# Layer norms of the attention stage moved from VectorE to GpSimd, with the side work one unit later

## The chip, the cores and the metric

The kernel runs on one core of a Trainium2 chip. The metric is the device time of one execution in microseconds (us). The engines are TensorE (PE in the profile, its weight loads PEld), VectorE (DVE), ScalarE (ACT), GpSimd (POOL) and SyncE (SP, which issues DMAs). Each has its own queue and works through it in order; they wait for each other on semaphores.

## The reference

A macaron block on x of shape 8 x 512 x 256, all float32:

```python
x = x + 0.5 * ffn(layernorm(x))      # mixture of experts: 4 groups x 2 experts
x = x + attn(layernorm(x))           # 16 heads of 16, windows of 128 tokens, stride 64
x = x + 0.5 * ffn(layernorm(x))      # the same weights again

# attn, per batch and head, for each of 7 windows:
scores = q @ k.T * scale + pos_bias
ow     = softmax(scores) @ v
# summed into the tokens, divided by how often a token was covered; then ctx @ Wo + bo
# ffn, per token: the best group by sigmoid(x @ macro_w), both of its experts,
# weights normalised;  out = sum_e w_e * (silu(x @ gate_e) * (x @ up_e)) @ down_e
```

## The kernel before

The program has three stages: the first feed-forward (to about 540 us of the span), the attention over 8 batches (547 to 1079 us), and the second feed-forward. The change touches the attention alone.

**Units.** A batch is 7 windows x 4 groups of heads = 28 units (`UNITS`, `u` = 0 to 27; `NQ` = 4 units make a window). Every engine has a function `batch(b, par, first_, last)` that goes over the 28 units. In unit u:

- PE does the scores of unit u+2 (`scores`, line 1098), the transposes of the probabilities of unit u (`turn`, line 925 from w_all), and probabilities times values of unit u-1 (`values`, line 1125).
- DVE adds the bias of unit u+2 and finds the maxima (`biased`, line 1571), and copies the transposed probabilities out of PSUM (`copy_pt`, line 1590). This copy marks a unit in the trace, and "copy u" below is its start in unit u.
- ACT takes the exponentials (line 880).

So every unit is a ring PE, DVE, ACT, PE, with two units of lead for the scores.

**Window work.** After the last unit of window n, DVE inverts the row sums (`inverse`, line 1597, at u % 4 = 0), POOL spreads them over the head's columns (`expand`, line 654), ACT copies the unnormalised result (`copy_values`, line 871, at u % 4 = 2), PE turns the factors (`factors`, line 1136, at u % 4 = 3), DVE multiplies (`weigh`, line 1604, in the next unit with u % 4 = 0), and POOL adds the window into the batch (`accumulate`, line 640).

**Side work.** The table `SIDE` says in which unit the other work of the batches is put: the preparation of the next batch b+1 (stats, norm, turn_prep, then the projections k, q, v), and the output projection and routing of batch b-1 (o, add, r_stats, r_norm, turn_route, logits, pick, choose, rank, place, scatter). `SIDE_LAST` is the table of the last batch, which prepares no other. An engine does what it knows of a step at the end of the unit under which the step stands; ACT does it two units later. Two layer norms are made in every ordinary batch. For the next batch: statistics on DVE (line 1285), mean and reciprocal root on POOL (`norm`, lines 662 to 670, eight small operations of which the last is a power), and the subtraction and multiplication on DVE (`normalise`, line 1264, steps norm0 and norm1, two tiles of 128 x 256 each), which write `xa`; PE then transposes `xa` (`turn_prep`) and projects. For the routing of the batch before: the same with r_stats, r_norm, r_norm0, r_norm1 and turn_route.

POOL has nothing that ties it to a unit but its waits: it does expand and accumulate at u % 4 = 0 ahead of the side steps of that unit, and after `place` it issues four scatters (line 579). The batches 1 to 6 run in a hardware loop of three rounds with two batches each. The batch numbers here start at 0: batch 3 begins at copy 746.41 us.

Of the kernel before, what the change touches and what calls it, by code (L numbers as in the profile page):

```python
# [7 lines left out]
ALU = mybir.AluOpType  # L8
# [4 lines left out]
B, S, D = 8, 512, 256  # L13
T = B * S
NT = T // P
TB = S // P
DC = D // P
# [14 lines left out]
NQ = H // HQ  # L32
# [24 lines left out]
OPEN = 1  # L57
# [11 lines left out]
def macaron_kernel(nc, x_in, Wq, bq, Wk, bk, Wv, bv, Wo, bo, pos_bias, macro_w, micro_w, gate_w, up_w, down_w, out):  # L69
    ctx = ExitStack()  # L70
    with ctx:
# [236 lines left out]
        def flat(v):  # L308
# [3 lines left out]

        SIDE = {0: ("stats0", "stats1", "norm"),
                2: ("norm0",),
                3: ("norm1",),
                4: ("turn_prep", "copy_prep"),
                5: ("k0", "high_k0", "residual"),
                6: ("k1", "high_k1", "low_k0"),  # L320
                7: ("q0", "high_q0", "low_k1"),
                8: ("q1", "high_q1", "low_q0"),
                9: ("o0", "low_q1"),
                10: ("o1", "add0"),
                11: ("o2", "add1", "r_stats0"),
                12: ("o3", "add2", "r_stats1"),
                13: ("v0", "copy_v0", "add3", "r_stats2"),
                14: ("v1", "copy_v1", "r_stats3", "r_norm"),
                15: ("v2", "copy_v2"),
                16: ("v3", "copy_v3", "r_norm0"),  # L330
                17: ("r_norm1",),
                18: ("turn_route", "copy_route"),
                19: ("logits0",),
                20: ("logits1", "exp_logits"),
                21: ("pick0",),
                22: ("pick1", "choose0"),
                23: ("choose1",),
                24: ("rank",),
                25: ("rank_base", "place", "scatter")}

        SIDE_LAST = {5: ("residual",),
                     6: ("o0",),
                     7: ("o1", "add0"),
                     8: ("o2", "add1", "r_stats0"),
                     9: ("o3", "add2", "r_stats1"),
                     10: ("add3", "r_stats2"),
                     11: ("r_stats3", "r_norm"),
                     13: ("r_norm0",),
                     14: ("r_norm1",),
                     15: ("turn_route", "copy_route"),  # L350
                     16: ("logits0",),
                     17: ("logits1", "exp_logits"),
                     18: ("pick0",),
                     19: ("pick1", "choose0"),
                     20: ("choose1",),
                     21: ("rank",),
                     22: ("rank_base", "place", "scatter")}
        PREP = ("stats0", "stats1", "norm", "norm0", "norm1", "turn_prep", "copy_prep", "k0", "k1", "high_k0",
                "high_k1", "low_k0", "low_k1", "q0", "q1", "high_q0", "high_q1", "low_q0", "low_q1", "v0", "v1", "v2", "v3",
                "copy_v0", "copy_v1", "copy_v2", "copy_v3")  # L360

# [186 lines left out]
        def _(pool):  # L548
# [108 lines left out]
            def norm(k, mean, rstd):  # L657
# [13 lines left out]
                assert step.n == P_NORM_STEPS  # L671
                pool.sem_inc(rstd_ready, 1)

            def choose(a):

                step = Chain(pool, p_route_step, a * P_ROUTE_STEPS)
                pool.wait_ge(oh_made, a + 1)
                pool.sem_inc(piece_open, 1)
                step(pool.tensor_copy(seen[:, 0], seen[:, TB]))
                for t in range(TB):  # L680
                    i = pool.tensor_tensor(seen[:, t + 1], seen[:, t], oh[:, t], ALU.add)
                    if t < TB - 1:
# [28 lines left out]
            def batch(b, par, first_, last):  # L711
                parts = step = None
                for u in range(UNITS):
# [17 lines left out]
                    for s in steps(u, first_, last):  # L731
                        if s == "norm":
                            norm(prep_use(b + 1), mean_b[:], ln_t[:, 4, :])
                        if s == "residual":
                            bias_residual(b - 1)
                        if s == "r_norm":
                            tok = token_no[:, bass.ds((b - 1) * TB, TB)] if type(b) is not int else token_no[:, (b - 1) * TB:b * TB]
                            norm(route_use(b - 1), stage[:, :, C_MEAN], stage[:, :, C_RSTD])
                            pool.tensor_copy(stage_i[:, :, C_TOK], tok).then_inc(tok_put, 1)
                        if s == "choose0":  # L740
                            parts = choose(b - 1)
                        if s in ("choose0", "choose1"):
# [177 lines left out]
        def _(pe):  # L920
# [220 lines left out]
            def batch(b, par, first_, last):  # L1141
                for u in range(UNITS):
# [5 lines left out]
                        values(b, par, u - 1, first_)  # L1148
                    elif not first_:
                        values(b - 1, 1 - par, UNITS - 1, False)  # L1150
                    if u % NQ == 3:
                        if u > NQ:
                            factors(b, par, u // NQ - 1)
                        elif not first_:
# [75 lines left out]
        def _(dve):  # L1230
# [382 lines left out]
            def batch(b, par, first_, last):  # L1613
                step = None
                for u in range(UNITS):
# [3 lines left out]
                    copy_pt(b, u, first_ and u < 2)  # L1619
                    n = u // NQ - 1  # L1620
                    if u % NQ == 0:
                        if n >= 1:
                            weigh(b, par, n - 1, first_ and n - 1 < 2)
                        elif not first_:
                            weigh(b - 1, 1 - par, NWIN - 1 + n)
                        if n >= 0:
                            inverse(b, par, n, first_ and n == 0)
                        elif not first_:
                            inverse(b - 1, 1 - par, NWIN - 1)
                    for s in steps(u, first_, last):  # L1630
                        if s == "stats0":
                            dve.wait_ge(xb_loaded, (b + 2) * 16)
                        if s in ("stats0", "stats1"):
                            for t in range(2):
                                tile_stats(prep_use(b + 1), xb, int(s[-1]) * 2 + t)
                        if s in ("norm0", "norm1"):
                            normalise(prep_use(b + 1), xb, mean_b[:], ln_t[:, 4, :], int(s[-1]))
                        if s in ("r_norm0", "r_norm1"):
                            norm_route(route_use(b - 1), stage, int(s[-1]))
                        if s in ("r_stats0", "r_stats1", "r_stats2", "r_stats3"):  # L1640
                            t = int(s[-1])
                            dve.wait_ge(res_ready, b * TB + (t + 1 - TB) + OPEN)
# [22 lines left out]
            biased(0, 0, True)  # L1665
            biased(0, 1, True)
            two_by_two(dve, batch)
            weigh(B - 1, 1, NWIN - 2)
            inverse(B - 1, 1, NWIN - 1)
            weigh(B - 1, 1, NWIN - 1)  # L1670
            for t in range(TB):
# [33 lines left out]
```

## Time and profile before

| | us |
|---|---|
| median of 3 runs | 1471.35 (1468.63 to 1472.25) |
| the profiled execution, its time | 1468.63 |
| its span, first to last instruction | 1466.9 |
| PE busy over the span | 1191.6 (81%) |
| DVE busy | 880.0 (60%) |
| ACT busy | 649.8 (44%) |
| POOL busy | 345.0 (24%) |
| mean granted TensorE clock | 0.933 |

A line of the timeline gives the start and the duration in us, the engine, the line of the kernel, the operation, output<-input by their names, the shapes and the count; in brackets stands how long the engine sat idle before it and what ended that. `w_all` is one large SBUF tensor that many of the attention's tiles share (probabilities, biased scores, row sums, the loaded batch), `stage` holds the batch whose output is routed, `bank` is PSUM, and `xa` the normalised rows.

### The profile page before, as it was taken

The numbers are of one execution on the slowest core, as the hardware profiler recorded it, in microseconds if no ns is written. First come the engines' busy times: TensorE is split into PE (matmuls) and PEld (weight loads), VectorE is DVE, ScalarE is ACT, GpSimd is POOL, SyncE is SP. The second block draws the span as 40 slices with busy tenths as digits, with TensorE's granted clock in tenths as the row PEclk, the third lists the DMA queues.
The fourth block names the chain that finished last, engine by engine and source line by source line (L and its number), as shares of the span: only waits on it lengthen the run. The fifth ranks groups of instructions, "written<-read, shape, count | busy, mean of one in ns | idle before, by whom it ended". The sixth has DMA issues, their size and how long they took to land.

```text
span 1466.9 us, 32780 instructions
## 1 busy us (share of the span) xinstructions
PE 1191.6 (81%) x8327; PEld 785.8 (54%) x8328; DVE 880.0 (60%) x3515; ACT 649.8 (44%) x2354; POOL 345.0 (24%) x576
## 2 busy tenths in 40 slices
PE   4423499999999458898989888898854999999996
PEld 4312266666666325564646565655542666666664
DVE  5698644444444627887868786878853444444442
ACT  1105322222222128877868776868731222222221
POOL 3312211111111301325243433334342011111111
PEclk9999999999999769998979898989875999999998
DMA  9700352100000243241413132323034121000000
GB/s 300 253 15 29 123 212 58 36 14 14 14 14 14 86 93 85 55 95 45 95 48 93 57 84 63 78 77 72 21 144 159 56 60 36 14 14 14 14 14 15
DMA packets 64029, 102.19 MB, mean 70 GB/s; under 512 B 8816, under 2 KB 42736, under 8 KB 63152
## 3 DMA queue, kind: packets, MB, share of 16 engines
q1 hardware_dynamic: 57104, 82.14, 19.4%
q0 software_dynamic: 6816, 18.81, 3.6%
q8 instruction: 43, 0.70, 0.2%
q14 instruction: 66, 0.54, 0.1%
HBM read 58.26 MB, written 36.36 MB: 65 GB/s over the span
## 4 chain that ended last, share of the span: by engine, by line
PE 58%; DVE 11%; issue 7%; ACT 7%; POOL 5%; DMA 2%; DVEq 0%; POOLq 0%; SPq 0%; ACTq 0%
PE bank L974 26%; PE bank L992 9%; PE bank L925 8%; PE bank L1064 4%; ACT w_all L880 4%; PE bank L1125 3%; DVE w_all L1571 3%; PE bank L1085 2%; PE bank L1072 2%; DVE hb L1400 2%; PE bank L1098 2%; POOL sorted_rows L579 2%; ACT sl L791 2%; PE bank L1136 1%; DVE w_all L1590 1%
## 5 line engine op out<-in xcount | busy, mean ns | idle before, releaser
L880 ACT ACTIVATE w_all<-w_all 128x128 f32<-128x128 f32 x896 | 348.2, 390 | 123.2 <-DVE w_all L1571 121.2
L974 PE MATMUL bank<-w_all,xt 128*128 x1680 | 389.5, 382 | 10.3 <-DVE xt L1412 3.5
L974 PEld LDWEIGHTS bank<-w_all,xt 128*128 128x128 f16 x1680 | 164.9, 98 | 194.3 <-issue 34.1
L1571 DVE CUSTOM_DVE_ANT_0 w_all<-bank,w_all 128x128 f32<-128x128 f32 x896 | 206.0, 286 | 101.0 <-PE bank L1098 79.5
L1400 DVE SCALAR_TENSOR_TENSOR hb<-bank,ew,sl 128x512 f32<-128x512 f32 x140 | 105.2, 751 | 204.9 <-ACT sl L791 204.9
L992 PE MATMUL bank<-w_all,ht 128*128 x1680 | 206.2, 273 | 1.2 <-DVE yt L1425 1.2
L791 ACT ACTIVATE sl<-bank,back 128x512 f32<-128x512 f32 x140 | 95.9, 685 | 236.3 <-PE bank L974 236.3
L992 PEld LDWEIGHTS bank<-w_all,ht 128*128 128x128 f16 x1680 | 164.2, 98 | 19.3 <-issue 1.7
L880 ACT ACTIVATION_READ_ACCUMULATOR w_all<-w_all 128x1 f32 x896 | 167.8, 187 | 0.0
L925 PE MATMUL bank<-ident,w_all 128*128 128x128 f32 x896 | 154.1, 299 | 14.0 <-ACT w_all L880 8.8
L1590 DVE COPY w_all<-bank 128x512 f32<-128x512 f32 x224 | 153.9, 687 | 6.1 <-PE bank L925 6.1
L795 ACT ACTIVATE xt<-bank 128x256 f16<-128x256 f32 x70 | 26.9, 384 | 246.7 <-PE bank L925 246.7
L925 PEld LDWEIGHTS bank<-ident,w_all 128*128 128x128 f32 x896 | 115.4, 154 | 34.2 <-ACT w_all L880 25.1
L1412 DVE SCALAR_TENSOR_TENSOR xt<-bank,xt 128x256 f16<-128x256 f32 x70 | 29.8, 425 | 159.5 <-ACT xt L795 159.5
L654 POOL TENSOR_SCALAR w_all<-w_all 128x256 f32<-128x256 f32 x56 | 53.1, 949 | 250.3 <-DVE w_all L1597 248.2
L925 PE MATMUL bank<-ident,xa 128*128 128x128 f32 x192 | 36.9, 355 | 87.6 <-DVE xa L1264 87.6
L593 POOL DMA_INDIRECT out<-yt,yidx x35 | 33.6, 959 | 300.3 <-DVE yt L1425 291.3
L593 POOL DMA_INDIRECT mid<-yt,yidx x35 | 33.6, 960 | 299.8 <-DVE yt L1425 299.8
L1418 DVE TENSOR_TENSOR ht<-bank,ht 128x512 f16<-128x512 f32 x140 | 95.4, 681 | 0.6 <-ACT ht L800 0.6
L925 PE MATMUL bank<-ident,hb 128*128 128x128 f32 x560 | 84.1, 273 | 0.0
L800 ACT CAST ht<-bank 128x512 f16<-128x512 f32 x140 | 81.5, 582 | 2.1 <-PE bank L925 2.1
L925 PEld LDWEIGHTS bank<-ident,xa 128*128 128x128 f32 x192 | 29.7, 185 | 92.3 <-DVE xa L1264 57.7
(219 smaller groups left out, 1613.3 us busy)
## 6 DMA issues: line engine op xcount, KB each, us to landing
big<-sorted_rows SPq DMA_DIRECT2D x70, 130.5 KB, 2.1
saved<-w_all SPq DMA_DIRECT2D x16, 512.0 KB, 2.8
w_all<-saved SPq DMA_DIRECT2D x4, 2048.0 KB, 14.6
big<-spread SPq DMA_DIRECT2D x48, 128.0 KB, 5.2
w_all<-mid SPq DMA_DIRECT2D x9, 512.0 KB, 3.6
big<-in_L_attn_hidden_states SPq DMA_DIRECT2D x8, 512.0 KB, 4.2
w_all<-in_L_ffn_gate_w SPq DMA_DIRECT2D x8, 512.0 KB, 10.2
w_all<-in_L_ffn_up_w SPq DMA_DIRECT2D x8, 512.0 KB, 9.6
```

Source lines behind the costliest of these rows:

```text
L593: pool.indirect_dma_start(dst, bass.IndirectOffsetOnAxis(ap=yidx[:, 0:1], axis=0), yt[:], None).then_inc(y_scattered, 16)
L791: nc.scalar.activation(sl[:, e], bank[2 * e][:], ACT.Silu, scale=back[:, 0:1]).then_inc(silu_done, 1)
L800: nc.scalar.copy(ht[:, e, 0], bank[4 + e][:]).then_inc(ht_high, 1)
L880: a = nc.scalar.activation(prob[:, u % NB, h], sbias[:, u % NB, h], ACT.Exp, bias=nmax[:, u % NB, h:h + 1], scale=-1.0, accum_out=rsum[:, ...
L925: return nc.tensor.transpose(dst, src, ident[:])
L974: mm = nc.tensor.matmul(bank[2 * e + w][:], xt[:, hx, c, :], flat(gu16[:, bass.ds(g * E + e, 1), w, hw, c, :]), start=(i == 0), stop=(i == ...
L992: mm = nc.tensor.matmul(bank[6][:, 0:D], ht[:, e, hh, f * P:(f + 1) * P], flat(d16[:, bass.ds(g * E + e, 1), hw, f, :]), start=(e == 0 and ...
L1064: mm = nc.tensor.matmul(bank[6 + m][:], w[:, c, m * P:(m + 1) * P], xnt[:, c, :], start=(c == 0), stop=(c == DC - 1))
L1400: nc.vector.scalar_tensor_tensor(out=hb[:, e], in0=bank[2 * e + 1][:], scalar=ew[:, e:e + 1], in1=sl[:, e], op0=ALU.mult, op1=ALU.mult).th ...
L1418: nc.vector.tensor_tensor(ht[:, e, 1], bank[4 + e][:], ht[:, e, 0], ALU.subtract).then_inc(ht_ready, 1)
L1571: i = nc.vector.tensor_tensor_reduce(out=sbias[:, u % NB, h], in0=bank[u % 2][:, h * W:(h + 1) * W], in1=nbias[:, head(u, h)], scale=1.0, ...
L1590: nc.vector.tensor_copy(pt_s[:, u % 2], bank[2 + u % 2][:]).then_inc(pt_ready, 1)
```

## The change

Four things are done together.

1. The subtraction and multiplication of both layer norms move from DVE (two steps of two tiles in two units) to POOL (one step of four tiles): steps `normal` and `r_normal`.
2. The second half of the statistics and `norm` go from unit 0 to unit 1; turn_prep goes from unit 4 to 5, and with it nearly every later step of `SIDE` one unit later. In `SIDE`, r_norm goes from unit 14 to 16 and r_normal stands in 17. In `SIDE_LAST`, r_norm goes from 11 to 12, r_normal stands in 13, and turn_route and what follows goes one unit earlier (15 to 14), though scatter stays in 22.
3. `factors` goes from u % 4 = 3 to u % 4 = 2.
4. `weigh` goes from u % 4 = 0 of the next window to u % 4 = 3, one unit earlier.

```diff
-        SIDE = {0: ("stats0", "stats1", "norm"),
-                2: ("norm0",),
-                3: ("norm1",),
-                4: ("turn_prep", "copy_prep"),
-                5: ("k0", "high_k0", "residual"),
...
-                14: ("v1", "copy_v1", "r_stats3", "r_norm"),
-                15: ("v2", "copy_v2"),
-                16: ("v3", "copy_v3", "r_norm0"),
-                17: ("r_norm1",),
-                18: ("turn_route", "copy_route"),
...
-                22: ("pick1", "choose0"),
-                23: ("choose1",),
-                24: ("rank",),
-                25: ("rank_base", "place", "scatter")}
+        SIDE = {0: ("stats0",),
+                1: ("stats1", "norm"),
+                2: ("normal",),
+                5: ("turn_prep", "copy_prep", "residual"),
+                6: ("k0", "high_k0"),
...
+                15: ("v1", "copy_v1", "r_stats3"),
+                16: ("v2", "copy_v2", "r_norm"),
+                17: ("v3", "copy_v3", "r_normal"),
+                19: ("turn_route", "copy_route"),
...
+                23: ("pick1", "choose0"),
+                24: ("choose1",),
+                25: ("rank",),
+                26: ("rank_base", "place"),
+                27: ("scatter",)}
...
+            def normal(k, src, mean, rstd):
+                pool.wait_ge(xnt_psum, k * DC + OPEN)
+                pool.sem_inc(piece_open, 1)
+                for t in range(TB):
+                    pool.tensor_scalar(xa[:, t, :], src[:, t, 0:D], mean[:, t:t + 1], rstd[:, t:t + 1],
+                                       ALU.subtract, ALU.mult).then_inc(xa_ready, 1)
...
-                    if u % NQ == 3:
+                    if u % NQ == 2:
                         if u > NQ:
                             factors(b, par, u // NQ - 1)
...
                     if u % NQ == 0:
-                        if n >= 1:
-                            weigh(b, par, n - 1, first_ and n - 1 < 2)
-                        elif not first_:
-                            weigh(b - 1, 1 - par, NWIN - 1 + n)
                         if n >= 0:
                             inverse(b, par, n, first_ and n == 0)
...
+                    if u % NQ == 3:
+                        if n >= 0:
+                            weigh(b, par, n, first_ and n < 2)
+                        elif not first_:
+                            weigh(b - 1, 1 - par, NWIN - 1)
```

On POOL, the place ahead of the routing norm, in a batch of the loop. Before: lines 650 and 654 are `expand`, 640 `accumulate`, 662 the first operation of `norm`.

```order
L645 TENSOR_TENSOR stage<-stage,w_all 128x4x256
L650 REGISTER_ALU
L654 TENSOR_SCALAR w_all<-w_all 128x256
L640 TENSOR_TENSOR ctxt<-ctxt,w_all 128x2x128
L650 REGISTER_ALU
L654 TENSOR_SCALAR w_all<-w_all 128x256
L640 TENSOR_TENSOR ctxt<-ctxt,w_all 128x2x128
L659 ISA
L662 TENSOR_TENSOR ln_t<-stats 128x4
```

After, where the same lines are numbered one higher:

```order
L646 TENSOR_TENSOR stage<-stage,w_all 128x4x256
L651 REGISTER_ALU
L655 TENSOR_SCALAR w_all<-w_all 128x256
L641 TENSOR_TENSOR ctxt<-ctxt,w_all 128x2x128
L651 REGISTER_ALU
L655 TENSOR_SCALAR w_all<-w_all 128x256
L641 TENSOR_TENSOR ctxt<-ctxt,w_all 128x2x128
L651 REGISTER_ALU
L655 TENSOR_SCALAR w_all<-w_all 128x256
L641 TENSOR_TENSOR ctxt<-ctxt,w_all 128x2x128
L660 ISA
L663 TENSOR_TENSOR ln_t<-stats 128x4
```

The norm now stands behind a third expand and accumulate, those of unit 16.

On PE, the place around turn_route. Before: line 1098 is `scores`, 925 with w_all `turn`, 1125 `values`, 925 with xa turn_route, 1136 `factors`, 939 the logits.

```order
L1098 MATMUL bank<-big,qs 128x256 x2
L925 MATMUL bank<-ident,w_all 128x128 x4
L1125 MATMUL bank<-w_all,va 32x128 x4
L1190 REGISTER_ALU
L929 ISA
L925 MATMUL bank<-ident,xa 128x128 x8
L1096 REGISTER_ALU
L1098 MATMUL bank<-big,qs 128x256 x2
L925 MATMUL bank<-ident,w_all 128x128 x4
L1125 MATMUL bank<-w_all,va 32x128 x4
L1132 REGISTER_ALU
L1136 MATMUL bank<-ident,w_all 128x128 x2
```

After, with the lines numbered twelve higher:

```order
L1144 REGISTER_ALU
L1148 MATMUL bank<-ident,w_all 128x128 x2
L1108 REGISTER_ALU
L1110 MATMUL bank<-big,qs 128x256 x2
L937 MATMUL bank<-ident,w_all 128x128 x4
L1137 MATMUL bank<-w_all,va 32x128 x4
L1202 REGISTER_ALU
L941 ISA
L937 MATMUL bank<-ident,xa 128x128 x8
L1108 REGISTER_ALU
L1110 MATMUL bank<-big,qs 128x256 x2
L937 MATMUL bank<-ident,w_all 128x128 x4
```

The factors of the window are now made ahead of turn_route, in unit 18, and no longer between turn_route and the logits.

On POOL, the place where a batch ends. Before: line 697 is the last operation of choose1, 703 the first of `place`.

```order
L697 TENSOR_TENSOR stage<-u,rs 128x4x2
L306 REGISTER_ALU
L650 REGISTER_ALU
L654 TENSOR_SCALAR w_all<-w_all 128x256
L640 TENSOR_TENSOR ctxt<-ctxt,w_all 128x2x128
L703 TENSOR_TENSOR place<-place,oh 128x16
```

After: line 689 is the last operation of choose0, 694 the first of choose1.

```order
L689 TENSOR_TENSOR seen<-seen,oh 128x4
L651 REGISTER_ALU
L655 TENSOR_SCALAR w_all<-w_all 128x256
L641 TENSOR_TENSOR ctxt<-ctxt,w_all 128x2x128
L694 TENSOR_TENSOR picked<-sg,oh 128x32
L306 REGISTER_ALU
L696 TENSOR_TENSOR halves_u<-picked 128x16
```

The expand and accumulate of unit 24 now come between choose0 and choose1, and choose1 stands right ahead of place and the scatters.

## Rows read from the trace of the kernel before

**Rows 1.** The windows view: busy us (count) of PE, PEld, DVE, ACT, POOL; granted clock, DMA

```profile
546.70:1079.00 532.30, 464.97 (x3922) 303.85 (x3920) 432.12 (x2325) 413.94 (x1924) 199.19 (x401) 0.91 0.27 67
680.00:685.00 5.00, 2.63 (x18) 2.07 (x19) 4.76 (x24) 2.81 (x14) 0.00 (x0) 0.50 0.16 42
```

**Rows 2.** The waits of 640 to 1080 us (total us, times, longest us)

```profile
DVE w_all L1571 <- PE bank L1098: 47.1, 50, 3.4
DVE xa L1264 <- POOLq L672: 10.4, 5, 4.1
```

**Rows 3.** Lines by form, 640 to 1080 us (count | busy, mean ns | idle); ident: whole span

```profile
L1604 DVE TENSOR_TENSOR w_all<-bank,w_all 128x256 f32<-128x256 f32 x45 | 18.7, 416 | 0.0
L654 POOL TENSOR_SCALAR w_all<-w_all 128x256 f32<-128x256 f32 x44 | 42.0, 955 | 182.3 <-DVE w_all L1597 180.3 <-POOL stage L697 1.8
L560 POOL TENSOR_SCALAR_AFFINE_SELECT ident<-ident 128x128 f32<-128x128 f32 x1 | 0.3, 293 | 0.2 <-POOL token_no L558 0.2
```

**Rows 4.** The timeline of batch 3, units 0 to 5 (its preparation)

```profile
746.41 0.69 DVE L1590 COPY w_all<-bank 128x512 f32<-128x512 f32 x1 [1.84 <-PE bank L925]
...
749.40 0.19 POOL L662 TENSOR_TENSOR ln_t<-stats 128x4 f32<-128x4 f32 x1
...
752.58 0.74 DVE L1264 TENSOR_SCALAR xa<-w_all,mean_b,ln_t 128x256 f32<-128x256 f32 x2 [0.84 <-POOLq L672]
...
755.46 1.09 PE L925 MATMUL bank<-ident,xa 128*128 128x128 f32 x8 [0.22 <-DVE xa L1264]
...
759.20 1.98 PE L1064 MATMUL bank<-xnt,w_all 128*128 128x512 f32 x4 [1.49 <-ACT xnt L776]
```

**Rows 5.** The timeline of batch 3, units 15 to 19 (its routing)

```profile
784.13 0.21 POOL L662 TENSOR_TENSOR ln_t<-stats 128x4 f32<-128x4 f32 x1 [2.80 <-DVE stats L1285]
...
784.79 0.69 DVE L1590 COPY w_all<-bank 128x512 f32<-128x512 f32 x1
...
787.15 0.69 DVE L1590 COPY w_all<-bank 128x512 f32<-128x512 f32 x1
...
787.38 0.19 POOL L739 COPY stage<-token_no 128x4 int32 x1 [0.24 <-POOL stage L670]
...
788.57 1.12 POOL L654 TENSOR_SCALAR w_all<-w_all 128x256 f32<-128x256 f32 x1 [0.99 <-DVE w_all L1597]
...
789.64 0.69 DVE L1590 COPY w_all<-bank 128x512 f32<-128x512 f32 x1
...
789.65 0.64 POOL L640 TENSOR_TENSOR ctxt<-ctxt,w_all 128x256 f32<-128x256 f32 x1
...
791.03 1.09 PE L925 MATMUL bank<-ident,xa 128*128 128x128 f32 x8 [0.22 <-DVE xa L1264]
...
794.50 1.06 PE L939 MATMUL bank<-wr,sl 128*128 128x12 f32 x8 [0.72 <-ACT sl L776]
```

**Rows 6.** The timeline where batch 1 ends and batch 2 begins

```profile
670.50 1.11 POOL L579 DMA_INDIRECT sorted_rows<-stage,pos  x1 [1.09 <-issue]
...
670.70 0.69 DVE L1590 COPY w_all<-bank 128x512 f32<-128x512 f32 x1
...
673.88 0.69 DVE L1590 COPY w_all<-bank 128x512 f32<-128x512 f32 x1
...
675.32 0.69 DVE L1590 COPY w_all<-bank 128x512 f32<-128x512 f32 x1
...
675.45 0.95 POOL L654 TENSOR_SCALAR w_all<-w_all 128x256 f32<-128x256 f32 x1
...
676.96 0.20 POOL L662 TENSOR_TENSOR ln_t<-stats 128x4 f32<-128x4 f32 x1
...
680.13 0.74 DVE L1264 TENSOR_SCALAR xa<-w_all,mean_b,ln_t 128x256 f32<-128x256 f32 x2 [4.13 <-POOLq L672]
```

**Rows 7.** The timeline of the last batch

```profile
1047.54 0.69 DVE L1590 COPY w_all<-bank 128x512 f32<-128x512 f32 x1
...
1053.31 1.04 PE L925 MATMUL bank<-ident,xa 128*128 128x128 f32 x8
```

More of the change, by code:

```diff
@@ L309, in flat @@
             return v.rearrange("p a d -> p (a d)")
-        SIDE = {0: ("stats0", "stats1", "norm"),
-                2: ("norm0",),
-                3: ("norm1",),
-                4: ("turn_prep", "copy_prep"),
-                5: ("k0", "high_k0", "residual"),
[L320 to L327, printed above, removed]
-                14: ("v1", "copy_v1", "r_stats3", "r_norm"),
-                15: ("v2", "copy_v2"),
-                16: ("v3", "copy_v3", "r_norm0"),
-                17: ("r_norm1",),
-                18: ("turn_route", "copy_route"),
-                19: ("logits0",),
-                20: ("logits1", "exp_logits"),
-                21: ("pick0",),
-                22: ("pick1", "choose0"),
-                23: ("choose1",),
-                24: ("rank",),
-                25: ("rank_base", "place", "scatter")}
-        SIDE_LAST = {5: ("residual",),
+        SIDE = {0: ("stats0",),
[3 more added lines that the diff above has]
+                6: ("k0", "high_k0"),
+                7: ("k1", "high_k1", "low_k0"),
+                8: ("q0", "high_q0", "low_k1"),
+                9: ("q1", "high_q1", "low_q0"),
+                10: ("o0", "low_q1"),
+                11: ("o1", "add0"),
+                12: ("o2", "add1", "r_stats0"),
+                13: ("o3", "add2", "r_stats1"),
+                14: ("v0", "copy_v0", "add3", "r_stats2"),
+                15: ("v1", "copy_v1", "r_stats3"),
+                16: ("v2", "copy_v2", "r_norm"),
+                17: ("v3", "copy_v3", "r_normal"),
+                19: ("turn_route", "copy_route"),
+                20: ("logits0",),
+                21: ("logits1", "exp_logits"),
+                22: ("pick0",),
+                23: ("pick1", "choose0"),
[3 more added lines that the diff above has]
+                27: ("scatter",)}
+        SIDE_LAST = {4: ("residual",),
                      6: ("o0",),
@@ L346, in macaron_kernel @@
                      10: ("add3", "r_stats2"),
[L347 to L358, printed above, removed]
+                     11: ("r_stats3",),
+                     12: ("r_norm",),
+                     13: ("r_normal",),
+                     14: ("turn_route", "copy_route"),
+                     15: ("logits0",),
+                     16: ("logits1", "exp_logits"),
+                     17: ("pick0",),
+                     18: ("pick1", "choose0"),
+                     19: ("choose1",),
+                     20: ("rank",),
+                     21: ("rank_base", "place"),
+                     22: ("scatter",)}
+        PREP = ("stats0", "stats1", "norm", "normal", "turn_prep", "copy_prep", "k0", "k1", "high_k0",
                 "high_k1", "low_k0", "low_k1", "q0", "q1", "high_q0", "high_q1", "low_q0", "low_q1", "v0", "v1", "v2", "v3",
@@ L733, in batch @@
                             norm(prep_use(b + 1), mean_b[:], ln_t[:, 4, :])
+                        if s == "normal":
+                            normal(prep_use(b + 1), xb, mean_b[:], ln_t[:, 4, :])
                         if s == "residual":
@@ L739, in batch @@
                             pool.tensor_copy(stage_i[:, :, C_TOK], tok).then_inc(tok_put, 1)
+                        if s == "r_normal":
+                            normal(route_use(b - 1), stage, stage[:, :, C_MEAN], stage[:, :, C_RSTD])
                         if s == "choose0":
@@ L1635, in batch @@
                                 tile_stats(prep_use(b + 1), xb, int(s[-1]) * 2 + t)
[L1636 to L1639, printed above, removed]
                         if s in ("r_stats0", "r_stats1", "r_stats2", "r_stats3"):
@@ L1667, in _ @@
             two_by_two(dve, batch)
-            weigh(B - 1, 1, NWIN - 2)
             inverse(B - 1, 1, NWIN - 1)
```

## The prediction, made before the changed kernel ran

> **What bounds the kernel now.** The windows view comes first: in the attention, 532.3 us long, PE is busy for 465.0, DVE for 432.1, ACT for 413.9 and POOL for 199.2 us [rows 1]. No engine is full, and three are near it: a ring. The waits say the same: DVE waits 47.1 us for the scores of PE between 640 and 1080 us, in 50 pieces of at most 3.4 us [rows 2]. A unit without side work takes 1.44 us from copy to copy (673.88 to 675.32, rows 6), and there PE and DVE both have about that much work. So a delay of PE or DVE goes straight into the time, and POOL matters only where it is asked for something before it is ready. The change takes work from DVE and gives it to POOL, so the question is, for each of the three things that POOL now hands to PE, when it is wanted and when it is ready. I read the timeline of an ordinary batch at both norms [rows 4, 5], of a batch end where POOL is late [rows 6], and of the last batch [rows 7].
>
> **The price of the moved operation.** The form that moves, a subtract and multiply over 128 x 256 with two scalars per partition, is nowhere on POOL in this trace. The nearest row is `expand`, a TENSOR_SCALAR of 128 x 256 with one operation and one such scalar: 955 ns in the mean [rows 3]. From above: two operations at the price of two, 1.86 us. From below: the AFFINE_SELECT of 128 x 128 took 293 ns [rows 3], so 256 columns would take 0.59 at most by that row, and about 0.5 if a part of it is fixed. I take 0.93, the same instruction on the same number of elements, a little under its mean, into which such long ones as the 1.12 of rows 5 go: 3.7 us for the four tiles (2.0 to 7.4). On DVE the two pieces of two tiles took 0.74 us each [rows 4].
>
> The Trainium skill (GPSIMD Engine Reference, section "4.1 Engine selection") calls one-input elementwise work on GpSimd roughly line-rate, and its section 3.1 names 1.03 cycles per element; at 1.2 GHz that is an estimate of 0.22 us and a dispatch, some 0.3 us. The trace does not agree for the nearest case: expand has one input and takes 0.95 us [rows 3]. By the rule the sum would come out some 35 us lower.
>
> **Term A: the routing norm, batches 1 to 6.** In batch 3 before, turn_route starts 6.24 us after copy 15 (791.03 - 784.79, rows 5). With all side work one unit later, the same place afterwards is reckoned from copy 16. POOL's order is now expand, accumulate, norm, token copy, r_normal. Expand started 1.42 us after the copy of its unit (788.57 - 787.15); the weigh of 0.42 us [rows 3] that lay between them is gone, which gives about 1.1. Expand 0.95 and accumulate 0.64 follow: 2.65. Norm took 3.25 us to the start of the token copy, and that takes 0.19 (784.13 to 787.38, rows 5): 6.1. The four tiles: 9.8 us. PE would want them 1.4 us after copy 18 (791.03 - 789.64), and two units with a v projection take 4.5 to 4.9 us (784.79 to 789.64), so at about 5.9. PE stands for some 4 us. Against before turn_route comes 9.8 - 6.24 = 3.56 us later; the 0.72 us that PE then waited for ACT ahead of the logits [rows 5] is hidden in it, since ACT has gone ahead meanwhile. Loss 2.8 us, times six: **+16.8**. What makes it so large is that r_norm was in a unit where POOL was idle (2.80 us of idle before its first instruction, rows 5) and now stands behind the expand and accumulate of unit 16, 2.65 us after a copy. What is queued behind PE's wait: scores, turn and values of every later unit, so the whole ring.
>
> **Term B: the preparation, batches 0, 1, 3, 5.** Before, the first instruction of norm came 2.99 us after copy 0, and turn_prep 9.05 us after it [rows 4]. Now the second half of the statistics comes after a unit more of bias and copy, 1.44, while the weigh of 0.42 has gone: norm starts at 4.0, takes 3.2 (749.40 to 752.58), then 3.7: ready at 10.9. Later by 1.85 us, of which 1.44 is the plain unit that now lies ahead of this place and no longer behind it, so 0.4 lost. On the other side PE stood 1.49 us ahead of k0 for the copies of ACT [rows 4]; these come sooner after a wait, and the factors now fill the rest: -1.3. Together -0.9, times four: **-3.6**. DVE's 0.84 us of waiting for the root and its two pieces are gone too, but they lie in the same stretch, in which POOL's chain now decides, so they are in this figure.
>
> **Term C: the batch ends.** Where the loop does not pause, POOL is still at the scatters when a batch begins: the expand of the last window starts 4.75 us after copy 0 of batch 2 (675.45 - 670.70), and DVE waits 4.13 us for the root [rows 6]; over the five batches the wait is 10.4 us [rows 2], 6.2 more than five times 0.84. That excess goes. But the scatters now come later: place is one unit later (1.44), and choose1 now stands behind the expand of unit 24, for which POOL has to wait until its window is done: I put that at 0.9, an estimate from a unit of 1.44 with its side work and the 1.1 of term A, less the short operations of choose0. The expand starts at 7.1 and ends at 8.0, while PE wants it for the factors already in unit 2, at about 3.6: it stands for 4.4 us. And the next norm follows it: 8.0 + 0.6 + 3.2 + 3.7 = 15.6, which is 4.7 later than in an ordinary batch, against 3.3 before. So in each of the batches 2, 4 and 6 the lateness grows by about 1.5: 4.6, with 3 x -0.9 as in term B: **+1.9**. The last batch has no preparation, but its factors wait in the same way: 2.3 later and asked for 1.4 earlier: **+3.5**. The wait at the factors and that at turn_prep are in series on one POOL chain; I count the later one once.
>
> **Term D: the last batch's routing.** Turn_route started 5.77 us after copy 12 [rows 7]. Now norm stands behind the expand of unit 12, so 9.8 by the sum of term A, and turn_route is wanted a unit earlier, which leaves a plain unit behind it: 4.0 + 1.4 - 0.7 = **+4.7**.
>
> **The rest.** The weigh of window 5 leaves the end of the program: -0.4. In the other windows weigh one unit earlier and factors one unit earlier move equal work; factors need ACT's copy, made right after the exponentials for which PE's turn waits anyway, and turn and values lie between: 0, and about 0.4 a window, the length of weigh, if that cover failed (22 us over 55 windows; I leave it out of the forecast). SP's loads of the next batch wait for xa and come some us later, with a batch ahead of them: 0. Last, the clock: after the wait of DVE in batch 2, in which PE was idle, the window 680 to 685 us has the granted clock at 0.50, that is 1.2 GHz [rows 1]. Some such periods move away, more come with PE's new waits; in many units DVE's work covers a slower PE. I take **+3** (0 to 10).
>
> **Sum.** 16.8 - 3.6 + 1.9 + 3.5 + 4.7 - 0.4 + 3 = +25.9 us. The profiled execution took 1468.63 us for a span of 1466.9, so 1494.5; the median of the runs lies 2.7 higher. I predict 1496.
>
> **The rivals.**
> 1. *The operation costs more on POOL*, up to 1.86 us. Four tiles in 14 chains: each 0.1 us more costs 5.6 us. From 1.2 us on the time is over 1510, at 1.86 it is 1548. For it: two operations, and small ones on POOL are dear for their size (0.19 us for four columns, rows 5). Against it: nothing in the rows.
> 2. *The operation is quick and the change wins.* The bound is that it takes no more than the AFFINE_SELECT of half its columns, 0.29 us [rows 3]. The chain of term A is then ready at 7.3 us (6.1 + 4 x 0.29) and costs about 0.3 a batch, terms B and C lose their waits (-2.9 a batch in place of -0.9, seven batches), the last batch keeps some +5.5: in all about -10, so 1461. DVE's relief, 28 pieces of 0.74 us (20.7 us), then comes through in part. The point at which gain turns to loss is 0.93 - 25.9/56 = 0.47 us for an operation. For it: the lower bound is near. Against it: expand.
>    The skill's rule on one-input work in the GPSIMD Engine Reference speaks for this rival.
> 3. *The ring takes up the waits.* While PE stands, DVE and ACT finish two units ahead; if the ring then runs faster than 1.44 a unit, half of the loss comes back: about +12, 1482, and with an operation of 0.6 us no change is left. Against it: units without side work already run at 1.44, PE's own work.
>
> **Chances.** The forecast 0.58, its own range 1480 to 1515. Rival 1 0.14, rival 2 0.16, rival 3 0.12. A measurement tells 0.3% (4.4 us) from no change. Slower: the forecast, rival 1 and half of rival 3, 0.78. Faster: three quarters of rival 2, 0.12. Within 0.3%: the rest, 0.10. The range, 1466 to 1528, takes in rival 3, the upper part of rival 2's outcomes and the lower of rival 1's.
>
> **What would show it.** The line of r_normal and normal with 0.93 us an operation; PE idle ahead of the transposes of xa, released by POOL, 4 us in every routing and about 2 in every preparation; PE idle ahead of the factors in unit 2 of batches 2, 4, 6 and 7, released by expand, 4 us; no wait of DVE for the root; the wait of DVE for scores longer, not shorter, than 47.1 us. I am wrong if the operation takes under 0.5 us, or if r_norm on POOL begins before the expand of unit 16.

## The result: slower, 1530.8 us

| | before | changed |
|---|---|---|
| median | 1471.05 (1468.63 to 1472.25) | 1530.8 (1528.1 to 1532.3) |
| ratio | | 1.0406, 95% interval 1.0386 to 1.0426 |
| span of the profiled execution | 1466.9 | 1525.0 |
| POOL busy over the span | 345.0 | 412.3 |
| DVE busy | 880.0 | 861.8 |
| mean granted TensorE clock | 0.933 | 0.916 |

The change costs 59.5 us. It was predicted slower by 25, so the direction was right and the size was not; 1530.8 lies outside the range of 1466 to 1528. From copy 0 of batch 0 to copy 0 of batch 7 the kernel takes 523.9 us where it took 475.9 (+48.0), and from there to the end 453.9 where it took 444.3 (+9.5).

The windows view of the changed kernel over its attention (busy us and count of PE, PEld, DVE, ACT, POOL; granted clock, DMA), to be read against [rows 1]:

```profile
547.20:1137.00 589.80, 482.95 (x3911) 322.01 (x3908) 413.70 (x2268) 417.51 (x1924) 267.10 (x458) 0.86 0.24 61
```

DVE is relieved of 18 us and POOL has 68 more, while the stretch is 57 us longer. The mean clock fell from 0.91 to 0.86: if only the two levels 0.5 and 1 occur, the time at 1.2 GHz went from about 0.18 x 532 = 96 to 0.28 x 590 = 165 us.

Its waits from 640 to 1140 us (engine and tile that waited, what released it; total us, times, longest):

```profile
DVE w_all L1583 <- PE bank L1110: 134.6, 77, 9.9
PE bank L937 <- POOL xa L679: 52.7, 12, 7.5
PE bank L1148 <- POOL w_all L655: 13.8, 6, 4.4
```

The second and third are new: PE stands for `xa` once in every norm, 12 times in this stretch, and for the expanded factors. The first is the shadow of the same waits on DVE, 134.6 us against 47.1 [rows 2]. DVE's wait for the root (10.4 us in rows 2) is gone. The lines by form give the price of the operation (count | busy us, mean ns | idle before):

```profile
L655 POOL TENSOR_SCALAR w_all<-w_all 128x256 f32<-128x256 f32 x46 | 42.7, 929 | 182.8 <-DVE w_all L1609 182.2 <-POOL stage L705 0.2
L679 POOL TENSOR_SCALAR xa<-stage 128x256 f32<-128x256 f32 x28 | 33.9, 1221 | 0.4
L937 PE MATMUL bank<-ident,xa 128*128 128x128 f32 x96 | 21.3, 396 | 52.7 <-POOL xa L679 52.7
```

The operation of the norm takes 1.22 us, not 0.93; expand beside it is as before. The transposes that follow the wait average 396 ns. The routing of batch 3, to be read against [rows 5], shows both:

```profile
808.72 0.69 DVE L1602 COPY w_all<-bank 128x512 f32<-128x512 f32 x1
809.80 0.93 POOL L655 TENSOR_SCALAR w_all<-w_all 128x256 f32<-128x256 f32 x1 [7.06 <-DVE w_all L1609]
810.69 0.64 POOL L641 TENSOR_TENSOR ctxt<-ctxt,w_all 128x256 f32<-128x256 f32 x1
811.28 0.21 POOL L663 TENSOR_TENSOR ln_t<-stats 128x4 f32<-128x4 f32 x1
...
814.81 3.64 POOL L679 TENSOR_SCALAR xa<-stage 128x256 f32<-128x256 f32 x3
...
819.71 1.97 PE L937 MATMUL bank<-ident,xa 128*128 128x128 f32 x8 [5.47 <-POOL xa L679]
...
821.90 1.06 PE L937 MATMUL bank<-ident,w_all 128*128 128x128 f32 x4
...
824.77 0.60 PE L937 MATMUL bank<-ident,w_all 128*128 128x128 f32 x4
```

The first line is copy 16. Expand starts 1.08 us after it, norm 2.56 after, `r_normal` 6.09 after, and PE gets `xa` 10.99 after. It had stood for 5.47 us. The eight transposes then take 1.97 us where they took 1.09 [rows 5], and the turn of the next unit 1.06 where one unit later it takes 0.60: PE runs at half clock for some 4 us after its wait (granted clock 0.50 from 819.7 to 823.8, 1.00 from 824.0). All six routings of the loop look like this (waits of 5.47 to 5.49 us); the last batch waits 7.49 us. The preparations wait 1.9 to 3.3 us, and after those the clock differs: in batch 5 it is 0.57 over the 3 us behind a wait of 1.93, in batch 6 it is 1.00 behind a wait of 2.99.

The beginning of batch 2 (copy 0 at 684.69), against [rows 6]:

```profile
690.43 0.96 POOL L580 DMA_INDIRECT sorted_rows<-stage,pos  x1 [0.30 <-issue]
691.43 0.93 POOL L655 TENSOR_SCALAR w_all<-w_all 128x256 f32<-128x256 f32 x1
692.42 1.22 PE L1148 MATMUL bank<-ident,w_all 128*128 128x128 f32 x4 [4.36 <-POOL w_all L655]
...
701.24 1.97 PE L937 MATMUL bank<-ident,xa 128*128 128x128 f32 x8 [2.58 <-POOL xa L679]
```

The four scatters end at 691.4, only then does POOL come to the expand, and PE stands for it in unit 2 for 4.36 us (2.0 in batches 4 and 6, 2.7 in batch 7).

### The profile page after: what moved, and what is told of

Same layout as the page of the kernel before. It is cut to its first block, busy times and chain, and to the rows that moved or that the text cites. A ratio compares the mean times of both kernels' runs of the same rounds, so it can differ in the third digit from the quotient of the medians.

```text
span 1525.0 us, 32769 instructions
## 1 busy us (share of the span) xinstructions
PE 1211.7 (79%) x8327; PEld 805.1 (53%) x8328; DVE 861.8 (57%) x3459; ACT 653.2 (43%) x2354; POOL 412.3 (27%) x632
## 4 chain that ended last, share of the span: by engine, by line
PE 52%; DVE 11%; POOL 11%; issue 10%; ACT 4%; DMA 2%; POOLq 1%; DVEq 0%; SPq 0%; ACTq 0%
PE bank L986 25%; PE bank L937 8%; PE bank L1004 8%; PE bank L1076 4%; POOL xa L679 3%; DVE w_all L1583 3%; DVE hb L1412 2%; ACT sl L803 2%; POOL sorted_rows L580 2%; PE bank L1137 2%; ACT w_all L892 2%; PE bank L1110 2%; DVE w_all L1602 1%; PE bank L951 1%; PE bank L1148 1%
## 5 line engine op out<-in xcount | busy, mean ns | idle before, releaser
L986 PE MATMUL bank<-w_all,xt 128*128 x1680 | 390.3, 383 | 11.9 <-DVE xt L1424 3.5
L937 PE MATMUL bank<-ident,w_all 128*128 128x128 f32 x896 | 157.7, 304 | 16.6 <-ACT w_all L892 10.8
L937 PE MATMUL bank<-ident,xa 128*128 128x128 f32 x192 | 44.8, 410 | 144.7 <-DVE xa L1276 85.5
L937 PEld LDWEIGHTS bank<-ident,w_all 128*128 128x128 f32 x896 | 119.7, 158 | 36.2 <-ACT w_all L892 25.7
L937 PEld LDWEIGHTS bank<-ident,xa 128*128 128x128 f32 x192 | 35.9, 214 | 149.2 <-POOL xa L679 55.2
## 6 DMA issues: line engine op xcount, KB each, us to landing
w_all<-in_L_ffn_up_w SPq DMA_DIRECT2D x8, 512.0 KB, 10.4
```

What stands on the lines that cost most here:

```text
L937: return nc.tensor.transpose(dst, src, ident[:])
L986: mm = nc.tensor.matmul(bank[2 * e + w][:], xt[:, hx, c, :], flat(gu16[:, bass.ds(g * E + e, 1), w, hw, c, :]), start=(i == 0), stop=(i == ...
```

## The experiments

Theory: the price is the length of the chain on POOL, in which the operation is the longest part, and what PE loses in clock after standing for it. Rivals: the early factors and weigh (booked at nothing in the sum), and the new places, above all r_norm in unit 16. The kernel before stood at 1471.0 to 1471.3 in all comparisons.

**The early factors and weigh alone.** The kernel before with

```diff
-                    if u % NQ == 3:
+                    if u % NQ == 2:
                         if u > NQ:
                             factors(b, par, u // NQ - 1)
...
+                    if u % NQ == 3:
+                        if n >= 0:
+                            weigh(b, par, n, first_ and n < 2)
```

> The kernel before with items 3 and 4 of the change alone: factors at u % 4 = 2, weigh at u % 4 = 3; norms on VectorE, side table as before. If the loss comes from POOL's chain (my account), this costs nothing: 1471 us, within 4. The rival, that factors a unit earlier uncover a wait which I booked at nothing, expects a wait of PE ahead of the factors in most of the 55 windows, and 5 us or more (up to 22) over before.

Measured: 1480.1 us, ratio 1.0055 (1.0037 to 1.0073), +9, so my expectation of no cost fell and the rival's 5 us or more came in, though with waits in far fewer windows than it said. In this table the cover fails in places. PE waits for expand 15.1 us in 13 pieces (5.6 in 3 in the kernel before), in unit 2 of later batches, in unit 26 behind choose1, and 5.0 us in the last batch:

```profile
PE bank L1136 <- POOL w_all L654: 15.1, 13, 5.0
```

**The changed kernel with the norms back on DVE** (two steps in units 3 and 4 and in 17 and 18, r_norm in 15, the last batch as before):

```diff
-                2: ("normal",),
+                3: ("norm0",),
+                4: ("norm1",),
...
-                16: ("v2", "copy_v2", "r_norm"),
-                17: ("v3", "copy_v3", "r_normal"),
+                17: ("v3", "copy_v3", "r_norm0"),
+                18: ("r_norm1",),
```

> The changed kernel with the subtraction and multiplication back on VectorE (two tiles in units 3 and 4 for the preparation, 17 and 18 for the routing, r_norm in unit 15, and the old table for the last batch); one unit later for the side work, factors and weigh as in the change. If the POOL operation and its chain are the loss, it falls back to before or a little under, since VectorE's wait for the root (10.4 us over five batches) has a unit more of cover: 1465 to 1473 us. If the later side work and the earlier factors are what costs, 1480 us or more.

Measured: 1474.6 us, ratio 1.0024 (1.0011 to 1.0037). Of the 59.5 us, 56 are gone, though the side work one unit later and the early factors remain. The place of r_norm and the table of the last batch went back together with the operation, so this run alone does not part them from it; the runs further down do. PE no longer waits for POOL ahead of the transposes of `xa`.

**r_norm one unit earlier.** The changed kernel with

```diff
-                15: ("v1", "copy_v1", "r_stats3"),
-                16: ("v2", "copy_v2", "r_norm"),
+                15: ("v1", "copy_v1", "r_stats3", "r_norm"),
+                16: ("v2", "copy_v2"),
```

> The changed kernel with r_norm in unit 15 and not 16, in the ordinary batches: on POOL it then stands ahead of the expand and accumulate of unit 16. By the chain: norm begins some 2.6 us sooner, but expand is held up by it, so r_normal ends about 1.6 us sooner; six batches, 10 us less: 1521 us. If the waits of PE cost over their length by a lower clock after them, a little more than that: down to 1512. If the place of r_norm does not matter, 1531.

Measured: 1522.7 us, 8 under the changed kernel. Unit 19 takes 6.91 us instead of 8.68: the expand and accumulate of unit 16 no longer stand ahead of norm.

**PE kept busy through its wait.** The changed kernel with eight matmuls that nobody reads, ahead of the routing's wait, and then also four ahead of the preparation's:

```diff
                             if not last:
                                 pe.wait_ge(v_ready, b * TB + 2 * TB)
+                                for _ in range(8):
+                                    nc.tensor.matmul(bank[6][:], ident[:], xnt[:, 0, :], start=True, stop=True)
                             turn_batch(route_use(b - 1))
```

> The changed kernel with eight extra matmuls of 128x512 on PE (into the bank that turn_route writes next) ahead of its wait for xa in unit 19 of the ordinary batches. They use about 4 us at full speed, in a wait of 5.4. Theory: part of the loss that the chain does not explain is PE at half clock after each long wait; then the eight transposes behind the wait take 1.09 us and not 1.97, the slow units 25 and 26 go, and 2 to 3 us a batch come back: 1513 to 1520 us. Rival: the slow stretches have nothing to do with that wait: 1531 us, or more if the matmuls do not fit into it.

> The changed kernel with eight idle matmuls of 128x512 ahead of the transposes of the routing (as in the run with these alone, 1525.5) and four ahead of those of the preparation, into a bank that nothing reads at that time. Theory (the granted clock falls where PE stands for some us, after the preparation's waits of 2 to 3 us as well, and that costs time): the clock stays up there as well; 2 to 6 us under 1525.5. Rival (in the preparation the waits are too short to cost clock, and the added matmuls only delay): 1525 to 1532.

Measured: 1525.5 us with the routing alone and 1513.9 with both, 5 and 17 under the changed kernel, although PE has more to do. Two rows of the windows view in batch 3 (columns as above), in which PE waits and then transposes. In the changed kernel, from 8.6 us after copy 16:

```profile
817.30:822.30 5.00, 2.59 (x12) 2.47 (x13) 0.00 (x0) 1.17 (x2) 2.36 (x2) 0.50 0.08 22
```

In the kernel with both sets of matmuls, from 8.4 us after copy 16, and then its whole attention:

```profile
807.90:812.90 5.00, 5.00 (x19) 2.59 (x18) 0.00 (x0) 0.30 (x1) 2.55 (x3) 1.00 0.12 29
...
548.30:1120.00 571.70, 521.12 (x4051) 331.76 (x4048) 412.90 (x2267) 414.71 (x1917) 265.84 (x458) 0.93 0.24 63
```

DVE is idle in both, so the ring stands as long in both. But the clock is granted in full in the second, and over its attention it is 0.93 against 0.86. Giving the clock back is therefore worth at least 17 us. Not all of it belongs to the change: by the same reckoning as above, the time at 1.2 GHz is 0.14 x 572 = 80 us here, 85 less than in the changed kernel, where the change had added only 165 - 96 = 69. In proportion about 14 of the 17 us are the change's, an estimate. The first of the two gained less than the 11 to 18 expected: unit 19 itself became 0.3 us longer (8.97), since the last added matmul ended 1.5 us after `xa` was there and the transposes, now at full clock, won back only 0.9. The second gained more than the 2 to 6 expected: unit 6, the one behind the preparation's wait, takes 3.37 us in every batch, where it had taken 3.4 to 4.9; and the wait for expand in unit 2 of batch 2 went from 4.36 to 2.12.

**A quick operation in its place.** The changed kernel with

```diff
-                    pool.tensor_scalar(xa[:, t, :], src[:, t, 0:D], mean[:, t:t + 1], rstd[:, t:t + 1],
-                                       ALU.subtract, ALU.mult).then_inc(xa_ready, 1)
+                    pool.memset(xa[:, t, :], 0.0).then_inc(xa_ready, 1)
```

> The changed kernel with the subtraction and multiplication of the attention's two norms left out (GpSimd fills xa with zero in four memsets of the same shape instead, placed and signalled as before), so an operation costs some 0.25 us, not 1.22. Theory (what makes the change slow is the length of the four operations at their place, 4.9 us, and the low clock after the waits): the wait at the routing transposes, 5.5 us, shrinks to 5.5 - 3.9 = 1.6 us and less of it stands at half clock; 14 chains x 3.9 = 54 us less at most, so 1476 to 1488, the rest over the kernel before being the factors (9) and the batch ends. Rival (the new places and the early factors cost most, the operation little): over 1505. Rival 2 of the prediction (a quick operation lets the change win): under 1467.

Measured: 1464.3 us, ratio 0.9956 (0.9939 to 0.9973). The kernel leaves both norms out, so it attends and routes with other values, but its second feed-forward is no shorter for that: 337.5 us from its first matmul to the end, against 337.6 in the changed kernel. Its lines by form:

```profile
L936 PE MATMUL bank<-ident,xa 128*128 128x128 f32 x120 | 18.9, 308 | 18.9 <-POOL xa L679 13.3 <-DVE xa L1275 5.6
L679 POOL MEMSET xa<- 128x256 f32 x56 | 14.9, 310 | 2.2 <-POOL ln_t L671 2.2
```

The time is under both theories' figures and is what rival 2 of the prediction said for a quick operation: the change then wins by 7 us. An operation has 14.9 / 56 = 0.27 us here and 67.8 / 56 = 1.21 in the changed kernel, so 0.94 us less in 56 of them bring 66.5 us, 1.26 us of time for each us of operation. The sum had counted 1.0. The 13.9 us beyond one for one are close to the 14 that the clock was reckoned at above.

**The operation alone.** The kernel before with its own places and factors (in the last batch r_normal in 13):

```diff
-                2: ("norm0",),
-                3: ("norm1",),
+                2: ("normal",),
...
-                16: ("v3", "copy_v3", "r_norm0"),
-                17: ("r_norm1",),
+                16: ("v3", "copy_v3", "r_normal"),
```

> The kernel before with its own table and its factors and weigh; only the operation moves to GpSimd, as one step of four tiles: normal in unit 2, r_norm stays in unit 14, r_normal behind the expand of unit 16, r_normal in 13 in the last batch. Theory (the operation's 4.9 us decides, wherever turn_prep and turn_route stay): POOL is ready with xa at unit 16's 2.65 + 4.9 = 7.5 us after copy 16 = 12.4 after copy 15 at least, against 6.24, but GpSimd has done the norm by then; PE stands some 3.5 us in each routing, 2 to 3 in each preparation: 7 x 2.5 + 6 x 3.5 + 4 = 43 us less what DVE's relief gives back and plus low clock: 1500 to 1520. Rival (the moved places, r_norm in 16 above all, are the main cause): 1471 to 1490.

Measured: 1533.8 us, ratio 1.0423 (1.0397 to 1.0449), as slow as the whole change and 14 above the top of what I expected. The lines by form:

```profile
L933 PE MATMUL bank<-ident,xa 128*128 128x128 f32 x112 | 26.7, 417 | 61.4 <-POOL xa L675 61.4
```

PE waits 61.4 us for `xa` in 14 pieces, where I had reckoned 7 x 2.5 + 6 x 3.5 + 4 = 42.5: the routings stand 4.6 us each and the preparations up to 7.0. These 19 us are more than the miss. Most transposes of `xa` also run at half clock (417 ns in the mean, against 308 in the kernel with the memset), which I had named without a figure.

**The factors in the changed kernel.** With factors and weigh put back to their old units, once in the changed kernel and once in the one with the norms on DVE:

```diff
-                    if u % NQ == 2:
+                    if u % NQ == 3:
                         if u > NQ:
                             factors(b, par, u // NQ - 1)
```

> The changed kernel with factors and weigh back where the kernel before has them; the rest as changed. Theory (the early factors cost 9 us on their own, but in the changed kernel part of that is hidden behind the longer waits for xa on the same GpSimd chain): 1523 to 1530. Rival (they account for most of the 17 us that the sum lacks between batch 0 and batch 7 beside the dearer operation): 1514 to 1520.

> The changed kernel's table with the norms on VectorE, as in the run that gave 1474.6, and now also factors and weigh where the kernel before has them. Theory (the early factors cost what they cost in the kernel before, 9 us, since PE waits for the expand in unit 2 of batches 2, 4, 6 and 7, 4.4 to 4.9 us each): 1464 to 1469, so a little faster than the kernel before. Rival (a factors step between the other work of a unit only moves a wait): 1473 to 1477.

Measured: 1530.4 us in the changed kernel (it has 1530.8) and 1475.3 with the norms on DVE (1474.6 with early factors). In the changed table the early factors cost nothing in all, with or without POOL's operation, though they cost 9 us in the table before. It is a balance: in the traces of the changed kernel and of this one they take 9.5 us off batches 0 to 6 and put 7.1 on the last. With the norms on DVE the wait only moves: PE stands less for expand (11.9 us instead of 24.0), and DVE's wait for the root, absent with early factors, is back with 15.3 us:

```profile
DVE xa L1277 <- POOLq L674: 15.3, 5, 4.9
```

So my expectation of 1464 to 1469 fell, and so did the idea that the early factors cost something in the changed kernel. The price of a small edit belongs to the table it is made in.

**The routing norm on an idle POOL.** The kernel before with its preparation on DVE and (in the last batch likewise, in unit 11)

```diff
-                14: ("v1", "copy_v1", "r_stats3", "r_norm"),
-                16: ("v3", "copy_v3", "r_norm0"),
-                17: ("r_norm1",),
+                14: ("v1", "copy_v1", "r_stats3", "r_norm", "r_normal"),
+                16: ("v3", "copy_v3"),
```

> The kernel before with only the routing norm's subtraction and multiplication on GpSimd, and there directly behind r_norm in unit 14 (unit 11 in the last batch), where GpSimd was idle; turn_route stays in 18, the preparation norm stays on VectorE. Theory (the operation costs nothing where GpSimd is idle and the asking is late enough): xa is ready 0.66 us before copy 15 + 3.25 + 0.19 + 4 x 1.22 = 7.7 us after copy 15, and PE wanted it at 6.2 with VectorE's two pieces still in the way; PE stands 1.5 to 2.9 us in six routings, VectorE is relieved of 1.5: 1471 to 1482. Rival (any placing of four operations on GpSimd costs like the run with the operation alone, half of whose 63 us were routings): over 1490.

Measured: 1483.4 us, ratio 1.0083 (1.0066 to 1.0100), +12, a little above the expected band. In batch 3 copy 15 is at 790.02 and the four operations end at 797.71, 7.7 us after it as reckoned. PE waits 12.9 us for `xa` in six pieces. What I had not counted is the queue behind the operation: in the last batch expand stands behind the four, and PE's factors wait for it:

```profile
1060.46 4.85 POOL L675 TENSOR_SCALAR xa<-stage 128x256 f32<-128x256 f32 x4
...
1065.30 0.93 POOL L651 TENSOR_SCALAR w_all<-w_all 128x256 f32<-128x256 f32 x1
...
1066.28 1.22 PE L1142 MATMUL bank<-ident,w_all 128*128 128x128 f32 x4 [3.83 <-POOL w_all L651]
```

**The routing a unit earlier in the kernel before**, an attempt at a faster kernel (all that follows turn_route moves with it, scatter to 24):

```diff
-                16: ("v3", "copy_v3", "r_norm0"),
-                17: ("r_norm1",),
-                18: ("turn_route", "copy_route"),
+                16: ("v3", "copy_v3", "r_norm0", "r_norm1"),
+                17: ("turn_route", "copy_route"),
```

> The kernel before with both halves of the routing norm in unit 16 on VectorE and all of the routing after it one unit earlier, scatter in 24. Theory (what POOL still has to do when a batch begins sets the wait of VectorE for the root, 10.4 us in all): the scatters end a unit sooner, the waits of up to 4.1 us at the beginnings of batches 2, 4, 6 shrink by 1.4 each; 4 to 6 us faster, 1465 to 1467. Rival (two steps in one unit lengthen VectorE's unit 16 and PE waits for it): same or up to 5 us slower.

Measured: 1487.1 us, ratio 1.0122 (1.0100 to 1.0143), +16, worse than either theory. DVE's wait for the root went only from 10.4 to 9.6 us. PE waits at the transposes for DVE's second piece 1.03 us in each batch of the loop instead of 0.22 (unit 16 takes 3.44 us instead of 2.49), and at the first logits, now in unit 18, 1.36 us for ACT's copies instead of 0.72. These are 9 of the 16 us; the rest is open. No kernel here that does the whole computation beats the one before.

## Why the prediction was wrong

**The price of the operation: the step that failed first.** It took 1.22 us, not the 0.93 that I chose; within the bounds of 0.5 to 1.86. Rival 1 has this step right, but at 1.22 us it gives 1512, so it is not enough alone. By the sum's own count the difference is 56 x 0.29 = 16.2 us. Expand does one operation with one scalar for each partition in 0.93, so the second operation and scalar together had a price of 0.29, and I gave them none. The Trainium skill (GPSIMD Engine Reference, section "4.1 Engine selection") calls one-input elementwise work roughly line-rate. The trace does not agree for this operation. Only the memset, which reads no input, comes near the estimate of some 0.3 us that I had worked out from section 3.1, with 0.27 us.

**The clock: the term that was mis-sized.** I took +3 us with a ceiling of 10. Keeping PE busy in its waits brought 17, of which some 14 belong to the change by the estimate above, 11 more than booked. I had looked at one low stretch before a change that makes 14 waits of 1.9 to 7.5 us, and argued that DVE's work covers a slower PE. But a PE that has stood is behind the whole ring, and nothing covers what follows: 0.88 us in the transposes alone, 0.46 in the turn behind them. It also multiplies the first error, as a longer operation makes more and longer low stretches (1.26 us for each us). The Trainium skill (TensorE: Matmul & The Clock Gate, section "HAM oscillation — how this bites in real kernels") tells of a kernel in which a wait in every tile returns TensorE to half rate every time. The trace agrees for the long waits: 0.50 over the 3 us after each of the seven routing waits of 5.5 us and more. After the shorter waits of the preparations it is 0.50 to 0.57 in five and 1.00 in two.

**Added up:** 25.9 + 16.2 + 11 = 53 of 59.5 us. The remaining 6 or so are open. Unit 26 is a candidate: it takes 2.8 us in the loop, where unit 25 with the same side work took 1.7, and it now holds factors as well; no run isolated it. The last step of the sum has a slip besides: 1494.5 and 2.7 are 1497, not 1496.

**Term A** had the chain right. I reckoned `xa` 9.8 us after copy 16; with 4 x 0.29 for the dearer operation that is 11.0, and it was 10.99. The part of r_norm's place was right in kind, and 8 us in size by the run that moved it. The loss for each batch, 2.8 in the sum, was 5.3 (units 16 to 22 after, 15 to 21 before): 1.2 for the operation, and the remaining 1.3 is what the transposes and the turn lose at half clock (0.88 + 0.46).

**Term B**: turn_prep 11.9 us after copy 0 in batch 3, where the sum has 10.9 + 1.2 = 12.1. Predicted a gain of 0.9 a batch; measured a loss of 2.0 in the mean of batches 0, 1, 3 and 5 (units 0 to 8 after, less a plain unit of 1.44, against 0 to 7 before). Of these 2.9 us the operation is 1.2, and with the matmuls ahead of the wait 1.4 go.

**Term C**: expand 6.7 us after copy 0 of batch 2 (7.1 reckoned), turn_prep 16.5 after (15.6 + 1.2). In batches 4 and 6 turn_prep comes after 14.2, so batch 2 did not stand for all three. **Terms C and D in the last batch** and the epilogue gave 3.5 + 4.7 - 0.4 = 7.8, with the operation 9.0, and 9.5 was measured. That they agree is luck. The 3.5 of term C do not appear (copy 14 comes 29.3 us after copy 0, 29.1 before), between copies 14 and 26 the batch loses 11.4 us, where term D with the dearer operation has 5.9 (copy 26 comes after 64.8 us, 53.2 before), the last unit takes 2.7 us more, and the stretch from copy 27 to the second feed-forward is 4.9 us shorter, where the sum has 0.4.

**Factors and weigh at nothing** came out for the changed kernel (0.4 us, within the spread), by a gain in the loop and a loss in the last batch. My reason, that ACT's copy and the turn cover it, does not hold: on the table before, 9 us were lost, with PE waiting for POOL's expand, for which the prediction had looked only at the beginnings of batches.

**Rival 2** had the right mechanism and did not occur: at 0.27 us the change gives 1464.3, near the 1461 worked out for 0.29. Drawn as a straight line between the two runs (an estimate), the change breaks even at about 0.27 + 6.8 / 70 = 0.37 us, not at 0.47. **Rival 3** did not occur: a batch loses more than its chain is late (5.3 us in the routing against 2.8 + 1.2), not half of it.

**The marks** named in the prediction were all there but the operation's 0.93 and the size of two waits: `xa` in the routings 5.5 us instead of 4, the factors 4.4, 2.0, 2.0 and 2.7 instead of 4 in each.

## What to carry to other kernels

An operation moved to an idle engine is priced at the place where its result is asked for: its length there, the queue ahead of it and behind it, and then the clock that TensorE loses while it stands. When the nearest row lacks one of the new operation's parts (a second operation, a second scalar), give that part a price, and give the clock after every new wait of TensorE a price too: in the changed kernel it fell with all waits of over 5 us and with most of 2 to 3 us. If such a wait can't be avoided, matmuls without use ahead of it can be worth more than they cost.

## What the runs showed of the hardware

On GpSimd, 128 x 256 float32: 0.27 us for a memset, 0.93 for a TENSOR_SCALAR with one operation, 1.22 with two operations and two scalars for each partition, 0.64 for a TENSOR_TENSOR (accumulate). The last is the odd one: two full inputs cost less than one input and a scalar. On TensorE, matmuls without use ahead of 13 waits raised the granted clock of the attention from 0.86 to 0.93 and took 17 us off a kernel of 1531; 12 of them came only when the seven waits of 1.9 to 3.3 us were filled too.
